# Values and sums of two quads of heads interleaved in the attention of a small conv-attention-experts network

## The chip, the cores and the metric

The kernel runs on one core of a Trainium2 chip. The time is device microseconds (us) of one execution, from start to end of the program on that core; a run of the kernel gives one such time, and the median of several is shown. A profile comes from one further execution with its own time.

## The reference, cut to what matters

```python
x = _L0_conv_ref(x, ...)                       # filter in the Fourier domain of the channels, 1x1 conv, gelu
t = _to_tokens(x)                              # 32 images x 196 tokens x 256 channels
t = t + _L1_attn_ref(_ln_t(t), ...)            # 16 heads of 16 channels
t = t + _L1_ffn_ref(_ln_t(t), ...)             # 8 experts, the best 2 per token, and a shared one

def _L1_attn_ref(x, ...):
    q, k, v = ...                              # from x @ w_qkv + b_qkv
    q = _layernorm(q, q_scale, q_bias)
    k = _layernorm(k, k_scale, k_bias)
    attn = jnp.einsum('bhnd,bhmd->bhnm', q, k) / jnp.sqrt(jnp.float32(D))
    attn = jax.nn.softmax(attn, axis=-1)
    out = jnp.einsum('bhnm,bhmd->bhnd', attn, v)
    out = out.transpose(0, 2, 1, 3).reshape(B, N, C)
    return out @ w_proj + b_proj
```

The change lies in the last three lines of the attention (the product with the values, the division by the sum of the exponentials, the projection) and in when the shared expert's weights are split into two halves of 16 bits each.

## The kernel before, in words

**Stages.** The 32 images are taken as 16 pairs of images; a pair has 392 tokens and is numbered `a = 2*j + u`. `attention` (L112) does all pairs: the filter and the conv, attention, the router and the shared expert. `experts` (L1216) then does the routed experts; the change does not touch it.

**The order of work.** `schedule` (L256) writes one order for all engines, and each engine fills the steps with its own part. Two *fronts* (pair 0, then pair 1) come first, with nine steps each (`front(s, ...)`, s = 0 to 8): 0 the transform, 1 the conv, 2 and 3 mean and variance, 4 and 5 queries and keys, 6 values, 7 and 8 the normalisation of queries and keys. Behind each of them stood `shared_weights(u)`. Then comes one `iteration` per pair: 16 *rounds*, and between them the front of the pair two further on, the row maxima of the next pair (`tile`, 16 of them, on rounds 5 to 13), the router of the pair before (`post`), and the shared expert of an earlier pair (`turns`, `slices`, `results`). After round 15 comes the *tail*: `rounds(16)`, `tail(0)`, front step 8, `tail(1)`. Pairs 4 to 11 run in a hardware loop, two per turn; the others are written out. Every engine works strictly in its own order and waits on semaphores.

**A round of attention.** TensorE writes the scores of 4 heads (a *quad*) for half of an image's tokens into `SC[0]`; ScalarE writes their exponentials into `PR` (L686); TensorE multiplies them by `V` (L1133). `V` has 32 columns per head: 16 of values and 16 of ones. So the product fills 32 rows of `AV` per head, 16 of sums over values and 16 that all hold the sum of the exponentials. Four rounds fill `AV[:, 0, 0:392]`: an even quad in the columns 0 to 195, an odd one in 196 to 391.

**The division.** After rounds 3, 7, 11 and 15 (in `rounds` at s = 4, 8, 12, 16, quarter k = 0 to 3) VectorE reads this twice: a shuffle that puts the sums beside the values (`OS`, L885), and a plain copy (`OC`, L887), which frees `AV` for the next quads. ScalarE turns `OS` into its inverse by a logarithm and an exponential (`inverse`, L671). VectorE multiplies `OC` and `OS` into `ON` (`quarter`, L870), three rounds later, and for the last quarter in the tail. In `ON` half of the 128 rows hold nothing of use, and the projection meets them with rows of zeros in `WP`; so it needs 4 chunks of 128 rows, one per quad (`project`, L1138): chunks 0 and 1 ahead of the last `ON`, 2 and 3 behind it, for both halves `m` of the channels. VectorE adds bias and residual from `AV` into `T2` (L908), and TensorE transposes for the next stages only behind that (`turns`, L1157).

**Values.** GpSimd adds the bias to the values and writes them into `V` in one operation (`values`, L482), in the tail of the iteration before.

**Shared weights.** The buffer `SW` is the room of `PR`, so the first exponential of pair 0 waits until both splits are done (`act.wait_ge(sw_lo, 2)`, L681). A split is a scaling on ScalarE (L590), a cast to 16 bits on VectorE (L743) and a subtraction on GpSimd (L480); SP loads the second weights into `SW` once the first are split (L412).

Of the kernel before, what the change touches and what calls it, by code (L numbers as in the profile page):

```python
# [63 lines left out]


def build(nc, x, filt, cst, conv_wT, conv_b, wqkT, bqk, qk_sb, wv, bv, wp, bp,
          gate, w1, b1, w2, b2, tab, token_row, out):
    entry_d = nc.dram_tensor("entry_d", [GROUPS * P, 2], F32).ap()
    ws_d = nc.dram_tensor("ws_d", [NE, 2, 2, P, CT * FF], F16).ap()
    rows_t = nc.dram_tensor("rows_t", [SHARED * SLOTS, C], F32).ap()  # L70
    with ExitStack() as whole:
        keep = Kept(whole, nc)
        attention(nc, keep, entry_d, ws_d, rows_t, x, filt, cst, conv_wT, conv_b, wqkT, bqk, qk_sb, wv, bv, wp, bp,
                  gate, w1, b1, w2, b2, tab, token_row, out)
        experts(nc, keep, entry_d, ws_d, rows_t, b1, b2, out)


# [32 lines left out]


def attention(nc, keep, entry_d, ws_d, rows_t, x, filt, cst, conv_wT, conv_b, wqkT, bqk, qk_sb, wv, bv, wp, bp,  # L112
              gate_w, w1, b1, w2, b2, tab, token_row, out):

    ctx = ExitStack()
    with ctx:
# [6 lines left out]
        def sem(name):  # L123
            return ctx.enter_context(nc.semaphore(name))
# [8 lines left out]
        QKS = sb("QKS", [P, 4])  # L133
        WV = sb("WV", [P, CT, C])
        BV = sb("BV", [TT, C])
        WP = sb("WP", [P, 4, C])
        BP = sb("BP", [P, CT])

        T = sb("T", [P, CT, 4 * NT])
# [28 lines left out]
        PRA = sb("PR", [P, 3, 2 * NT])  # L168
        PR = [PRA[0:TT, i, :].rearrange("p (h i n) -> p h i n", h=2, i=2) for i in range(3)]
        SW = PRA[:].rearrange("p a n -> p (a n)")[:, 0:WN]  # L170
        OS = [sb(f"OS{i}", [P, 2, HW]) for i in range(2)]
        OC = [sb(f"OC{i}", [P, 2, HW]) for i in range(2)]
        ON = sb("ON", [P, 4, NT])
        EPS = sb("EPS", [P, 2])
        FILL = sb("FILL", [P, C])
        WC = [sb(f"WC{i}", [P, WCH]) for i in range(2)]
# [63 lines left out]
        st_done, ex_done, pv_done, o_evac = sem("st_done"), sem("ex_done"), sem("pv_done"), sem("o_evac")  # L240
        mx_set, eps_set, rd_done = sem("mx_set"), sem("eps_set"), sem("rd_done")
        div_done, proj_done, t2_done = sem("div_done"), sem("proj_done"), sem("t2_done")
        sums_ready, o_copied = sem("sums_ready"), sem("o_copied")
        xs_turned, xs_evac, trb_done, y_out = sem("xs_turned"), sem("xs_evac"), sem("trb_done"), sem("y_out")
        hs_done, hg_done, hhs_done, hls_done = sem("hs_done"), sem("hg_done"), sem("hhs_done"), sem("hls_done")
        ys_done, ys_evac = sem("ys_done"), sem("ys_evac")
# [9 lines left out]
        def schedule(eng, front, rounds, tile, centre, tail, post, shared_weights, turns, slices, results,  # L256
# [58 lines left out]
            for u in range(2):  # L315
                for s in range(9):
                    if s in HALF_AT.values():
                        half(s, 0, u)
                    front(s, 0, u)
                    if s == 1:  # L320
                        close()
                    if u == 1 and s in FIRST_TILES:
                        for t in FIRST_TILES[s]:
                            tile(t, 0, 0)
                    if u == 1 and s == 7:
                        centre(0, 0)
                shared_weights(u)
            iteration(0, 0)
            iteration(0, 1)
            iteration(1, 0)  # L330
# [10 lines left out]


        FIRST = 1
        N_IN = 16

        block = ctx.enter_context(nc.Block())

# [1 line left out]
        def _(sp):  # L349
            for dst, src in ((K[:], cst), (CW, conv_wT), (CB[:], conv_b), (WQT, wqkT), (BQ[:], bqk),  # L350
# [2 lines left out]
                             (TKN[:], token_row[:, 0:COMBOS])):  # L353
                sp.dma_start(dst, src).then_inc(consts_in, 16)
            sp.dma_start(BV[:], bv.partition_broadcast(TT)).then_inc(consts_in, 16)
            sp.dma_start(SB1[:], b1[:, NE, :]).then_inc(consts_in, 16)
            sp.dma_start(SB2[:], b2[NE * C:NX * C].partition_broadcast(TT)).then_inc(consts_in, 16)

# [109 lines left out]
        def _(pool):  # L468
# [13 lines left out]
            def values(j, u):  # L482
                a = 2 * j + u
                pool.wait_ge(v_evac, a + 1)
                if isinstance(a, int) and a < 2:
                    pool.wait_ge(vones_set, 2)
                    pool.wait_ge(consts_in, N_IN * 16)
                else:
                    pool.wait_ge(pv_done, STEPS * (a - 1) + FIRST)
                nc.gpsimd.tensor_tensor(V[u][:, :, :, 0:HD], VS[:].rearrange("p t (h d) -> p t h d", d=HD),  # L490
                                        BV[:].rearrange("p (o h d) -> p o h d", o=1, d=HD)
                                        .to_broadcast([TT, COMBOS, HEADS, HD]), ALU.add).then_inc(v_set, 1)

            def tail(i, j, u):
                if i == 0 and not (isinstance(j, int) and 2 * (j + 1) + u >= PAIRS):
# [85 lines left out]
        def _(act):  # L581
# [88 lines left out]

            def inverse(a, k):  # L671
                act.wait_ge(o_evac, 4 * a + k + 1)
                sums = OS[k % 2][:].rearrange("p i n -> p (i n)")
# [44 lines left out]
        def _(dve):  # L718
# [103 lines left out]
            def front(s, j, u):  # L822
# [19 lines left out]
                                            .to_broadcast([P, CT, NT]), ALU.mult).then_inc(xn_done, 1)  # L842
                if s == 6:
                    dve.wait_ge(v_done, a + 1)
                    wait(dve, v_set, a)
# [24 lines left out]
            def quarter(a, k):  # L870
                img, b = divmod(k, 2)
                dve.wait_ge(rd_done, 8 * a + 2 * k + 2 + FIRST)
                if k == 0:
                    dve.wait_ge(proj_done, 2 * a + FIRST)
                dve.wait_ge(o_copied, 4 * a + k + 1)
                nc.vector.tensor_tensor(ON[:, 2 * b:2 * b + 2, img * HW:(img + 1) * HW], OC[k % 2][:], OS[k % 2][:],
                                        ALU.mult).then_inc(div_done, 1)

            def rounds(s, j, u):
                a = 2 * j + u  # L880
                if s % 4 == 0 and s > 0:
                    k = s // 4 - 1
                    dve.wait_ge(pv_done, STEPS * a + s + FIRST)
                    dve.sem_inc(sums_ready, 1)
                    nc.vector.stream_shuffle(OS[k % 2][:].rearrange("p i n -> p (i n)"), AV[:, 0, 0:NT],  # L885
                                             [HD + i % HD for i in range(32)]).then_inc(o_evac, 1)
                    nc.vector.tensor_copy(OC[k % 2][:].rearrange("p i n -> p (i n)"), AV[:, 0, 0:NT]).then_inc(o_copied, 1)  # L887
                if s % 4 == 3 and s > 4:
                    quarter(a, s // 4 - 1)
                if s in LOW_AT:  # L890
                    low_half(4 * a + LOW_AT.index(s), LOW_AT.index(s))
# [77 lines left out]
        def _(pe):  # L969
# [144 lines left out]
            def rounds(s, j, u):  # L1114
                a = 2 * j + u
                if s < STEPS:
                    img, quad, kt = s // 8, s // 2 % 4, s % 2
                    if s == 0:
                        pe.wait_ge(max_in[u], 32 * (j + 1))
                    pe.wait_ge(ex_done, STEPS * a + s + FIRST)  # L1120
                    scores(SC[0], KS[u], QS[u], 2 * quad, img * HW + kt * TT, img * HW, STACK + 1, st_done)
                if s > 0:
                    p = s - 1
                    img, quad, kt = p // 8, p // 2 % 4, p % 2
                    if p == 0:
                        pe.wait_ge(v_set, a + 1)
                    if p == 0:
                        pe.wait_ge(t2_done, 2 * a + FIRST)
                    elif p % 4 == 0:
                        pe.wait_ge(o_copied, 4 * a + p // 4)  # L1130
                    pe.wait_ge(ex_done, STEPS * a + s + FIRST)
                    for h in range(4):
                        mm = nc.tensor.matmul(AV[32 * h:32 * h + 32, 0, quad % 2 * HW:(quad % 2 + 1) * HW],  # L1133
                                              V[u][:, 2 * img + kt, 4 * quad + h, :], PR[p % 3][:, h % 2, h // 2, :],
                                              start=(kt == 0), stop=(kt == 1), tile_position=(0, 32 * h))
                    mm.then_inc(pv_done, 1)

            def project(m, quads):  # L1138
                for q in quads:
                    mm = nc.tensor.matmul(AV[:, m, 0:NT], WP[:, q, m * P:(m + 1) * P], ON[:, q, :],  # L1140
                                          start=(q == 0), stop=(q == 3))
                return mm

            def tail(i, j, u):
                a = 2 * j + u
                if i == 1:
                    pe.wait_ge(div_done, 4 * a + 3 + FIRST)
                    if not (isinstance(a, int) and a < 2):
                        pe.wait_ge(ys_evac, 2 * a - 2)
                    project(1, (0, 1))  # L1150
                    pe.wait_ge(o_copied, 4 * a + 4)
                    project(0, (0, 1))
                    pe.wait_ge(div_done, 4 * a + 4 + FIRST)
                    project(1, (2, 3)).then_inc(proj_done, 1)
                    project(0, (2, 3)).then_inc(proj_done, 1)

            def turns(i, c):  # L1157
                if i == 0:
# [397 lines left out]
```

## Time and profile before

| | |
|---|---|
| median of 3 runs | 2059.79 us (2059.73 to 2061.41) |
| profiled execution, its own time | 2053.59 us |
| its span | 2051.8 us |
| TensorE matmuls, busy | 1784.0 us (87%) |
| VectorE, busy | 1218.3 us (59%) |
| ScalarE, busy | 916.7 us (45%) |
| GpSimd, busy | 851.8 us (42%) |
| granted clock of TensorE, mean share of the full one | 0.947 |

PE is TensorE's matmul, PEld its weight load, DVE VectorE, ACT ScalarE, POOL GpSimd, SP the queue that issues most transfers. A name such as `ON<-OC,OS` says what an instruction writes and reads; L876 is line 876 of the kernel. In square brackets stands the idle time of the engine just before, and what ended it. Matmuls are pipelined, so their durations overlap.

### The profile page before, as it was taken

To read this page: it belongs to the slowest core of one execution; us is meant where nothing else is said; L and a number is where in the kernel's file an instruction comes from. 1 tells how busy PE (TensorE), PEld (TensorE's weight loads), DVE (VectorE), ACT (ScalarE), POOL (GpSimd) and SP (SyncE) were. 2 spreads that over 40 slices of the span, in tenths; PEclk is the share of its full clock that TensorE was granted. 3 is DMA by queue.
4 is the path that set the end of the run, shared out by engine and by line. 5 is a ranking of instruction groups with operands and counts; after the bars stand their busy time and mean duration, and the time that the engine had idled before them with its cause. 6 is when DMAs were issued, how large, how long until landed. Compare 5 with 4: busy or idle time off the path is not lost. (4 is left out here: it accounts for less than half of the span.)

```text
span 2051.8 us, 44500 instructions
## 1 busy us (share of the span) xinstructions
PE 1784.0 (87%) x14280; PEld 1222.8 (60%) x14280; DVE 1218.3 (59%) x2874; ACT 916.7 (45%) x1526; POOL 851.8 (42%) x947
## 2 busy tenths in 40 slices
PE   4657789899889888888889988886899999999997
PEld 2223345455445445454555555555799989989996
DVE  1344657657657566565576576453566666666665
ACT  1224445545545545545545444542344444444443
POOL 1211132532532533523424523452455555555554
PEclk7768899999999999999999998998999999999999
DMA  3304322332432322323314314216532323222222
GB/s 116 79 18 93 86 64 73 90 77 69 90 81 65 86 70 69 91 64 77 94 48 95 73 50 86 55 29 241 178 51 44 50 49 46 49 49 46 49 49 41
DMA packets 125996, 150.12 MB, mean 73 GB/s; under 512 B 18958, under 2 KB 105026, under 8 KB 125504
## 3 DMA queue, kind: packets, MB, share of 16 engines
q1 hardware_dynamic: 99808, 117.50, 22.0%
q0 software_dynamic: 25792, 29.87, 9.0%
q8 instruction: 79, 1.29, 0.3%
q10 hardware_dynamic: 288, 1.22, 0.2%
q14 instruction: 29, 0.24, 0.0%
HBM read 90.79 MB, written 58.19 MB: 73 GB/s over the span
## 5 line engine op out<-in xcount | busy, mean ns | idle before, releaser
L686 ACT ACTIVATE PR<-SC 98x784 f32<-98x784 f32 x256 | 210.8, 823 | 412.9 <-PE SC L1093 404.2
L1300 ACT ACTIVATE H<-hp,B1E 128x256 f32<-128x256 f32 x448 | 212.3, 474 | 337.7 <-PE hp L1437 337.0
L866 DVE TENSOR_REDUCE MX<-SC 98x4 f32<-98x784 f32 x256 | 249.2, 974 | 105.5 <-PE SC L1093 105.1
L1437 PE MATMUL hp<-XT,W1H 128*128 128x256 f16 x1792 | 298.9, 274 | 1.9 <-SPq L1285 1.9
L1437 PE MATMUL hp<-XT,W1L 128*128 128x256 f16 x896 | 245.4, 274 | 0.0
L1447 PE MATMUL yp<-W2H,HH 128*128 x896 | 245.1, 274 | 0.0
L1447 PE MATMUL yp<-W2L,HH 128*128 x896 | 245.0, 273 | 0.0
L1447 PE MATMUL yp<-W2H,HL 128*128 x896 | 245.0, 273 | 0.0
L1336 DVE TENSOR_TENSOR HL<-H,HH 128x256 f16<-128x256 f32 x448 | 191.3, 427 | 15.5
L1397 POOL DMA_INDIRECT out<-Y,DEST x112 | 183.5, 1638 | 31.7 <-issue 17.5
L517 POOL TENSOR_TENSOR LO<-QC,HI 128x784 f16<-128x784 f32 x32 | 58.3, 1821 | 320.2 <-DVE HI L858 320.2
L1437 PEld LDWEIGHTS hp<-XT,W1H 128*128 x1792 | 176.1, 98 | 23.2 <-issue 2.1
L1093 PE MATMUL SC<-KS,QS 48*98 48x196 f16 x1024 | 97.8, 271 | 79.0 <-DVE MX L866 76.9
L1202 PE MATMUL AV<-S2H,HHS 128*98 128x256 f16 x512 | 145.9, 285 | 5.9 <-DVE HLS L952 3.0
L1133 PE MATMUL AV<-PR,V 98*32 98x196 f32 x2048 | 143.0, 352 | 8.8 <-ACT PR L686 8.8
L1093 PEld LDWEIGHTS SC<-KS,QS 48*98 48x98 f16 x1024 | 43.7, 122 | 173.5 <-DVE MX L866 103.4
L1341 DVE SCALAR_TENSOR_TENSOR Y<-yp,B2E 128x256 f32<-128x256 f32 x112 | 42.4, 420 | 176.2 <-PE yp L1447 176.2
L530 POOL TENSOR_TENSOR XR<-XNT,XR 98x1024 f16<-98x1024 f32 x16 | 34.1, 2129 | 263.8 <-DVE XR L812 263.8
L1189 PE MATMUL F<-XC,S1H 128*128 128x392 f16 x512 | 131.0, 338 | 13.3 <-ACT RQ L634 11.3
L553 POOL DMA_INDIRECT entry_d<-ENTRY,SLOT x128 | 125.0, 976 | 40.4 <-issue 40.4
L1202 PE MATMUL AV<-S2L,HHS 128*98 128x256 f16 x512 | 141.4, 276 | 0.0
L1202 PE MATMUL AV<-S2H,HLS 128*98 128x256 f16 x512 | 141.4, 276 | 0.0
(181 smaller groups left out, 3696.9 us busy)
## 6 DMA issues: line engine op xcount, KB each, us to landing
WC<-in_w SPq DMA_DIRECT2D x64, 256.0 KB, 4.5
FL<-in_filt SPq DMA_DIRECT2D x16, 588.0 KB, 7.3
QS<-split_d SPq DMA_DIRECT2D x96, 98.0 KB, 4.0
KS<-split_d SPq DMA_DIRECT2D x96, 98.0 KB, 5.1
ws_d<-WCH_H SPq DMA_DIRECT2D x64, 128.0 KB, 1.8
ws_d<-WCH_L SPq DMA_DIRECT2D x64, 128.0 KB, 1.9
X<-in_x SPq DMA_DIRECT2D x16, 392.0 KB, 6.3
split_d<-HI SPq DMA_DIRECT2D x16, 392.0 KB, 3.4
```

The lines of the kernel that those rows point to most:

```text
L553: nc.gpsimd.indirect_dma_start(entry_d, bass.IndirectOffsetOnAxis(ap=SLOT[:, k:k + 1], axis=0), ENTRY[:, c, i, 1:3], None).then_inc(sent, 16)
L686: nc.scalar.activation(PR[s % 3].rearrange("p h i n -> p h (i n)"), SC[0][0:TT, :, 0:NT], ACT.Exp, scale=HD ** -0.5).then_inc(ex_done, 1)
L866: nc.vector.tensor_reduce(MX[:, 0:2, 2 * pp:2 * pp + 2, combo], SC[1][0:TT, :, 0:NT].rearrange("p h (i n) -> p h i n", i=2), AX.X, ALU.max ...
L1093: mm = nc.tensor.matmul(slot[0:TT, hh, i * HW:(i + 1) * HW], lhs[r, pair0 + i, at:at + TT], rhs[r, pair0 + i, width:width + HW], start=Tru ...
L1133: mm = nc.tensor.matmul(AV[32 * h:32 * h + 32, 0, quad % 2 * HW:(quad % 2 + 1) * HW], V[u][:, 2 * img + kt, 4 * quad + h, :], PR[p % 3][:, ...
L1189: mm = nc.tensor.matmul(F[:, f % 2, 0:NT], w[:, at], XT[:, x, :], start=(k == 0 and w is S1H and x == k), stop=(k == CT - 1 and w is S1L))
L1202: mm = nc.tensor.matmul(AV[0:TT, 1, t % 2 * C:(t % 2 + 1) * C], h[:, f, t * TT:(t + 1) * TT], w[:, f * C:(f + 1) * C], start=(f == 0 and h ...
L1300: nc.scalar.activation(H[f % 4][:], hp[f % 4][:, 0:SLOTS], ACT.Gelu, bias=bias[:, f:f + 1], scale=1.0 / WSCALE).then_inc(gelu_done, 1)
L1336: nc.vector.tensor_tensor(HL[:, f, :], H[f % 4][:], HH[:, f, :], ALU.subtract).then_inc(hl_done, 1)
L1397: nc.gpsimd.indirect_dma_start(out, bass.IndirectOffsetOnAxis(ap=DEST[:, u, s:s + 1], axis=0), Y[u][:, s, :], None, compute_op=ALU.add).th ...
L1437: mm = nc.tensor.matmul(hp[f % 4][:, 0:SLOTS], w[:, at], XT[:, x, :], start=(k == 0 and w is w1h and x == k), stop=(k == CT - 1 and w is w1l))
L1447: mm = nc.tensor.matmul(yp[s][:, 0:C], h[:, f, s * P:(s + 1) * P], w[:, at], start=(f == 0 and h is HH and w is w2h), stop=(f == FT - 1 an ...
```

## The change

`V` keeps 32 columns per head, but for the heads of an odd quad the ones come first and the values behind them. So even quads leave values in the rows 0 to 15 of each 32 of `AV` and sums in 16 to 31, and odd quads the other way round. VectorE makes one tile of values from both (`OC`, 128 rows x 196) and one of sums (`SUMS`) by two copies and two copies under the constant mask `ODD` (a new input, [128, 196] of 32 bits), and then shuffles the sums to their values (`OS`). The order is: copy of the odd half, copy of the even half, two predicated copies, of which the second frees `AV`, then the shuffle. `inverse` and `quarter` work on 196 columns in place of 392, `ON` and `WP` have 2 chunks in place of 4, `project` has 4 matmuls in place of 8, and GpSimd writes `V` in four operations in place of one. `shared_weights(0)` moves to the first front, behind step 5, and `shared_weights(1)` to the second front, behind step 4 and its tiles.

```diff
-        WP = sb("WP", [P, 4, C])
+        WP = sb("WP", [P, 2, C])
...
+        SUMS = sb("SUMS", [P, HW])
+        OS = [sb(f"OS{i}", [P, HW]) for i in range(2)]
+        OC = [sb(f"OC{i}", [P, HW]) for i in range(2)]
+        ON = sb("ON", [P, 2, NT])
+        ODD = sb("ODD", [P, HW], U32)
...
-                shared_weights(u)
+                    if (u, s) in ((0, 5), (1, 4)):
+                        shared_weights(u)
...
+            sp.dma_start(ODD[:], odd).then_inc(consts_in, 16)
...
-                nc.gpsimd.tensor_tensor(V[u][:, :, :, 0:HD], VS[:].rearrange("p t (h d) -> p t h d", d=HD),
-                                        BV[:].rearrange("p (o h d) -> p o h d", o=1, d=HD)
-                                        .to_broadcast([TT, COMBOS, HEADS, HD]), ALU.add).then_inc(v_set, 1)
+                for q in range(4):
+                    nc.gpsimd.tensor_tensor(quads[:, :, q, :, q % 2 * HD:(q % 2 + 1) * HD], vs[:, :, q],
+                                            bias[:, :, q].to_broadcast([TT, COMBOS, 4, HD]), ALU.add).then_inc(v_set, 1)
...
-                nc.vector.tensor_tensor(ON[:, 2 * b:2 * b + 2, img * HW:(img + 1) * HW], OC[k % 2][:], OS[k % 2][:],
+                nc.vector.tensor_tensor(ON[:, b, img * HW:(img + 1) * HW], OC[k % 2][:], OS[k % 2][:],
                                         ALU.mult).then_inc(div_done, 1)
...
-                    dve.sem_inc(sums_ready, 1)
-                    nc.vector.stream_shuffle(OS[k % 2][:].rearrange("p i n -> p (i n)"), AV[:, 0, 0:NT],
-                                             [HD + i % HD for i in range(32)]).then_inc(o_evac, 1)
-                    nc.vector.tensor_copy(OC[k % 2][:].rearrange("p i n -> p (i n)"), AV[:, 0, 0:NT]).then_inc(o_copied, 1)
+                    even, odd_quad = AV[:, 0, 0:HW], AV[:, 0, HW:NT]
+                    nc.vector.tensor_copy(SUMS[:], odd_quad).then_inc(picked, 1)
+                    nc.vector.tensor_copy(OC[k % 2][:], even).then_inc(picked, 1)
+                    dve.wait_ge(picked, 12 * a + 3 * k + 1)
+                    dve.sem_inc(picks_ready, 1)
+                    nc.vector.copy_predicated(SUMS[:], ODD[:], even).then_inc(picked, 1)
+                    dve.wait_ge(picked, 12 * a + 3 * k + 2)
+                    dve.sem_inc(picks_ready, 1)
+                    nc.vector.copy_predicated(OC[k % 2][:], ODD[:], odd_quad).then_inc(o_copied, 1)
+                    dve.wait_ge(picked, 12 * a + 3 * k + 3)
+                    dve.sem_inc(picks_ready, 1)
+                    nc.vector.stream_shuffle(OS[k % 2][:], SUMS[:],
+                                             [(i + HD) % 32 for i in range(32)]).then_inc(o_evac, 1)
...
-                                          start=(q == 0), stop=(q == 3))
+                                          start=(q == 0), stop=(q == 1))
...
-                    project(1, (0, 1))
+                    project(1, (0,))
                     pe.wait_ge(o_copied, 4 * a + 4)
-                    project(0, (0, 1))
+                    project(0, (0,))
                     pe.wait_ge(div_done, 4 * a + 4 + FIRST)
-                    project(1, (2, 3)).then_inc(proj_done, 1)
-                    project(0, (2, 3)).then_inc(proj_done, 1)
+                    project(1, (1,)).then_inc(proj_done, 1)
+                    project(0, (1,)).then_inc(proj_done, 1)
```

## Rows read from the trace of the kernel before

**Rows 1.** Windows: stretch, length, busy us per engine (instructions), TensorE clock, DMA share, GB/s.

```profile
438.78:515.95 77.17, 69.31 (x527) 39.64 (x527) 49.66 (x94) 39.35 (x63) 30.32 (x28) 0.98 0.32 77
515.95:591.74 75.79, 67.80 (x527) 39.20 (x527) 49.84 (x94) 39.46 (x63) 30.51 (x28) 1.00 0.36 80
```

**Rows 2.** Timeline of one tail: start, duration (us), engine, line, operation, shapes, [idle before].

```profile
515.82 0.59 DVE L885 STREAM_SHUFFLE OS<-AV 128x392 f32<-128x392 f32 x1
...
515.95 2.90 PE L1140 MATMUL AV<-ON,WP 128*128 128x392 f32 x8 [0.61 <-DVE YS L960]
...
516.79 2.34 POOL L490 TENSOR_TENSOR V<-VS,BV 98x1024 f32<-98x1024 f32 x1
...
517.44 0.90 ACT L661 ACTIVATE RQ<-F,EPS 128x784 f32<-128x784 f32 x1
517.56 1.99 DVE L876 TENSOR_TENSOR ON<-OC,OS 128x392 f32<-128x392 f32 x1 [0.71 <-ACT OS L676]
...
519.48 0.96 DVE L851 TENSOR_TENSOR QC<-QC,RQ 128x784 f32<-128x784 f32 x1
...
519.61 2.90 PE L1140 MATMUL AV<-ON,WP 128*128 128x392 f32 x8 [0.76 <-DVE ON L876]
...
522.65 0.63 DVE L908 SCALAR_TENSOR_TENSOR T<-AV,BP,T 128x392 f32<-128x392 f32 x1 [0.35 <-PE AV L1140]
...
523.34 0.52 PE L1168 MATMUL AV<-IDH,XR 98*128 98x98 f16 x8 [0.53 <-DVE T L908]
```

**Rows 3.** Timeline of round 8 of one pair.

```profile
1189.45 0.59 DVE L885 STREAM_SHUFFLE OS<-AV 128x392 f32<-128x392 f32 x1
...
1190.41 0.41 DVE L789 TENSOR_REDUCE RK<-A 98x32 f32<-98x256 f32 x1
...
1192.38 0.37 PE L1093 MATMUL SC<-KS,QS 48*98 48x196 f16 x4 [0.24 <-DVE MX L866]
```

**Rows 4.** Timeline of the second front's beginning.

```profile
82.44 4.05 POOL L480 TENSOR_TENSOR S1L<-PR,S1H 128x2048 f16<-128x2048 f32 x1
...
82.99 3.93 DVE L832 TENSOR_TENSOR G<-G,RQ 128x392 f32<-128x392 f32 x1
...
98.38 0.17 PEld L1093 LDWEIGHTS SC<-KS,QS 48*98 48x98 f16 x4 [1.10 <-DMA KS<-split_d]
...
101.09 2.38 PE L997 MATMUL F<-G,K 128*128 128x392 f32 x4 [0.32 <-POOL G L509]
```

**Rows 5.** Timeline of the first rounds, one engine's answer after another.

```profile
156.53 0.82 ACT L686 ACTIVATE PR<-SC 98x784 f32<-98x784 f32 x1 [7.24 <-POOL S2L L480]
...
159.62 3.27 SPq L401 DMA_DIRECT2D KS<-split_d  x6
...
169.35 0.37 PE L1093 MATMUL SC<-KS,QS 48*98 48x196 f16 x4
171.95 1.58 PE L997 MATMUL F<-T,K 128*128 128x392 f32 x4 [2.22 <-POOL T L505]
```

**Rows 6.** Timeline of the tail of pair 14, which has no front.

```profile
1286.66 5.50 PE L1140 MATMUL AV<-ON,WP 128*128 128x392 f32 x16 [0.41 <-DVE YS L960]
...
1288.23 0.57 DVE L876 TENSOR_TENSOR ON<-OC,OS 128x392 f32<-128x392 f32 x1 [0.71 <-ACT OS L676]
```

**Rows 7.** Groups by form, ScalarE: busy us, mean ns | idle before.

```profile
L676 ACT ACTIVATE OS<-OS 128x392 f32<-128x392 f32 x64 | 33.9, 530 | 2.0
```

**Rows 8.** One line's instructions: duration ns min/median/max, first and last start.

```profile
L517 POOL TENSOR_TENSOR LO<-QC,HI x32: 1666/1760/2585, 76.0 to 1228.0; 128x784 f16<-128x784 f32 x32
```

**Rows 9.** Page, part 6: issues, KB each, median us to landing.

```profile
KS<-split_d SPq DMA_DIRECT2D x96, 98.0 KB, 5.1
```

**Rows 10.** Timeline of a stalled tail.

```profile
602.66 0.29 PE L1168 MATMUL AV<-IDH,XR 98*128 98x98 f16 x3 [2.71 <-issue]
```

**Rows 11.** Windows around that stall, columns as in rows 1.

```profile
600.10:603.50 3.40, 0.84 (x5) 0.62 (x5) 0.00 (x0) 0.90 (x2) 2.91 (x4) 1.00 0.74 238
603.50:606.90 3.40, 3.40 (x16) 1.17 (x15) 0.00 (x0) 1.12 (x2) 2.61 (x3) 0.50 0.35 24
```

More of the change, by code:

```diff
@@ L66, in build @@
 def build(nc, x, filt, cst, conv_wT, conv_b, wqkT, bqk, qk_sb, wv, bv, wp, bp,
-          gate, w1, b1, w2, b2, tab, token_row, out):
+          gate, w1, b1, w2, b2, tab, token_row, odd, out):
     entry_d = nc.dram_tensor("entry_d", [GROUPS * P, 2], F32).ap()
@@ L73, in build @@
         attention(nc, keep, entry_d, ws_d, rows_t, x, filt, cst, conv_wT, conv_b, wqkT, bqk, qk_sb, wv, bv, wp, bp,
-                  gate, w1, b1, w2, b2, tab, token_row, out)
+                  gate, w1, b1, w2, b2, tab, token_row, odd, out)
         experts(nc, keep, entry_d, ws_d, rows_t, b1, b2, out)
@@ L112, in attention @@
 def attention(nc, keep, entry_d, ws_d, rows_t, x, filt, cst, conv_wT, conv_b, wqkT, bqk, qk_sb, wv, bv, wp, bp,
-              gate_w, w1, b1, w2, b2, tab, token_row, out):
+              gate_w, w1, b1, w2, b2, tab, token_row, odd, out):
     ctx = ExitStack()
@@ L170, in attention @@
         SW = PRA[:].rearrange("p a n -> p (a n)")[:, 0:WN]
-        OS = [sb(f"OS{i}", [P, 2, HW]) for i in range(2)]
-        OC = [sb(f"OC{i}", [P, 2, HW]) for i in range(2)]
-        ON = sb("ON", [P, 4, NT])
+        SUMS = sb("SUMS", [P, HW])
[3 more added lines that the diff above has]
+        ODD = sb("ODD", [P, HW], U32)
         EPS = sb("EPS", [P, 2])
@@ L242, in attention @@
         div_done, proj_done, t2_done = sem("div_done"), sem("proj_done"), sem("t2_done")
-        sums_ready, o_copied = sem("sums_ready"), sem("o_copied")
+        picked, picks_ready, o_copied = sem("picked"), sem("picks_ready"), sem("o_copied")
         xs_turned, xs_evac, trb_done, y_out = sem("xs_turned"), sem("xs_evac"), sem("trb_done"), sem("y_out")
@@ L343, in attention @@
         FIRST = 1
-        N_IN = 16
+        N_IN = 17
         block = ctx.enter_context(nc.Block())
@@ L489, in values @@
                     pool.wait_ge(pv_done, STEPS * (a - 1) + FIRST)
-                nc.gpsimd.tensor_tensor(V[u][:, :, :, 0:HD], VS[:].rearrange("p t (h d) -> p t h d", d=HD),
-                                        BV[:].rearrange("p (o h d) -> p o h d", o=1, d=HD)
-                                        .to_broadcast([TT, COMBOS, HEADS, HD]), ALU.add).then_inc(v_set, 1)
+                quads = V[u][:].rearrange("p t (q h) w -> p t q h w", h=4)
+                vs = VS[:].rearrange("p t (q h d) -> p t q h d", q=4, d=HD)
+                bias = BV[:].rearrange("p (o q h d) -> p o q h d", o=1, q=4, d=HD)
+                for q in range(4):
+                    nc.gpsimd.tensor_tensor(quads[:, :, q, :, q % 2 * HD:(q % 2 + 1) * HD], vs[:, :, q],
+                                            bias[:, :, q].to_broadcast([TT, COMBOS, 4, HD]), ALU.add).then_inc(v_set, 1)
             def tail(i, j, u):
@@ L672, in inverse @@
                 act.wait_ge(o_evac, 4 * a + k + 1)
-                sums = OS[k % 2][:].rearrange("p i n -> p (i n)")
+                sums = OS[k % 2][:]
                 nc.scalar.activation(sums, sums, ACT.Ln).then_inc(rd_done, 1)
@@ L844, in front @@
                     dve.wait_ge(v_done, a + 1)
-                    wait(dve, v_set, a)
+                    wait(dve, v_set, 4 * a)
                     nc.vector.tensor_copy(VS[:].rearrange("p (a b) c -> p a (b c)", a=2), F[0:TT]).then_inc(v_evac, 1)
@@ L1125, in rounds @@
                     if p == 0:
-                        pe.wait_ge(v_set, a + 1)
+                        pe.wait_ge(v_set, 4 * a + 4)
                     if p == 0:
@@ L1519 @@
     wpj = np.asarray(L1_attn_w_proj)
-    wp = np.zeros((4, 4, 32, C), wpj.dtype)
-    wp[:, :, :HD] = wpj.reshape(4, 4, HD, C)
+    wp = wpj.reshape(2, 2, 4, HD, C).transpose(0, 2, 1, 3, 4)
     qk = np.stack([np.tile(np.asarray(v), P // HD) for v in
@@ L1538 @@
         "bv": bqkv[2 * C:],
-        "wp": wp.reshape(4, P, C).transpose(1, 0, 2),
+        "wp": wp.reshape(2, P, C).transpose(1, 0, 2),
         "bp": tiles(L1_attn_b_proj),
@@ L1547 @@
         "token_row": np.arange(TOK, dtype=np.float32).reshape(NTT, TT).T,
+        "odd": np.broadcast_to(np.arange(P, dtype=np.uint32)[:, None] // HD % 2, (P, HW)),
     }
```

## The prediction

> **What bounds the kernel now.** I read the stretches first: from one tail of a pair to the next (a tail is the end of a pair's sixteen rounds, where the projection stands) TensorE is busy 67.80 of 75.79 us [rows 1]. It runs its program in order, so the question for every saved matmul is whether TensorE or somebody it waits for sets the pace just there. The timeline of one tail answers it [rows 2]; the same pattern stands in 14 of the 16 tails. The first half of the projection begins 0.61 us late, on the addition that frees the other half of `AV`. The second half begins 0.76 us late, on the last `ON`. That `ON` took 1.99 us, because it stood behind GpSimd's `V<-VS,BV` of 2.34 us. After it VectorE normalises the keys of the next pair (519.48 on) and only then adds the two halves of `T2`. The first transposes after the tail, L1168, wait for the second of them, 0.53 us. So at the tail a chain of VectorE, ScalarE and GpSimd ends last: TensorE is behind it by only 0.35 us, the wait of the second `T2` for the projection. In the middle of a pair, at round 8, TensorE waits 0.24 us for a row maximum (MX) [rows 3], again VectorE. At the start two stalls are large: 3.93 us in one addition of the second front [rows 4], and a first exponential that comes 7.24 us late [rows 5].
>
> **Projection, 4 chunks to 2.** Four products of 392 columns less per pair: half of 2.90 + 2.90 us [rows 2], 2.90 us a pair, 46 us in all. That is the gain if TensorE ends last. At the 14 regular tails I count from the start of the shuffle, 515.82. The `ON` ahead of it has half the columns. A product in SBUF takes 0.57 us at 392 columns [rows 6] and 0.96 at 784 [rows 2], 1.0 ns a column, so it is 0.20 shorter and the picks begin at 515.62. The old order needed 0.59 us to the sums. The new order puts two copies and two predicated copies ahead of the shuffle. Shuffle and copy of 392 columns follow one another at 0.48 us (0.96 for both, [rows 3]), so 196 columns follow at 0.28; four of them and a shuffle of 0.39 (0.59 less 0.20) end at 515.62 + 1.12 + 0.39 = 517.13. ScalarE's logarithm and exponential take 0.53 each at 392 columns [rows 7] against 0.90 at 784 [rows 2]: 0.9 ns a column, so 0.36 each at 196, and they end at 517.9, against 517.5 before. Behind them in ScalarE's queue stand the two steps of the key's root, 0.90 and about 0.86, so the root is there at 519.75, and VectorE's key product starts at 519.8 in place of 519.48. GpSimd's value write, now four pieces (2.35 us together, up to 3 with their fixed costs), is over by then. From the key product to the second `T2` passed 3.17 us with 0.35 of waiting: 519.8 + 2.82 = 522.6 against 522.65. So the saved TensorE time turns into waiting, but for 0.1 us: 14 x 0.1 = **-1.4 us**. Bounds for one tail are +0.4 (value pieces that alternate with VectorE and push it back) and -0.5; the top, all 2.90, is a rival below.
>
> At the last two tails there is no next front and no value write. There `ON` is done 2.14 us after the projection's start and the projection runs on to 5.50 [rows 6]: TensorE ends last. New: `ON` at about 2.45 (by the same 0.3 us as above), the second half 1.45 behind it, 3.95 in place of 5.45: -1.5 each, **-3.0 us**.
>
> **Picks in the middle of a pair.** Two reads of `AV`, 0.96 us [rows 3], become five operations of 196 columns, 5 x 0.28 = 1.40, and up to 0.1 for the waits between them. At round 8 VectorE has no gap from the picks to the maximum that TensorE waits for, so all of this is on the path: +0.55, less 0.1 because the `ON` just ahead is shorter (the next operation there waits for ScalarE, and gets no more of it). I take **0.45 x 12 pairs = +5.4 us**. No row shows a predicated copy. Its bounds: no dearer than a plain copy and without waits, 0.3; twice the price, 1.0 (12 us in all). At rounds 4 and 12 VectorE waits for others behind the picks, so I count nothing there; if that cover were gone, it would be the same 0.45 again.
>
> **Shared weights beside the fronts.** The first split moves from behind the first front to its key projection, where VectorE and GpSimd wait for TensorE for some 6 us; GpSimd's 4.05 us then end before the values are needed. It takes with it ScalarE's scaling, VectorE's cast and, in SP's queue, the wait for the split and the reload of 1 MB, which pass ahead of the stores of the split queries and keys. In its new place that wait ends some 10 us before those stores can issue. What goes: the addition of 3.93 us, of which 3.4 was standing behind GpSimd [rows 4]. What is late next: the first tile of maxima, which waits for the key stack's transfer. That depends on the low half of the second front half, which gains at most 0.9 (GpSimd's subtraction took up to 2.585 beside the cast and 1.67 without, [rows 8]). So the tile comes at 97.4, its maximum ends about 1.4 later (no longer behind `XC`), a second tile follows, and the product of 101.09 starts at about 99.1: **-2.0 us** (0 to -3.4).
>
> The second split leaves the first round. Exponential 0 then follows its scores, at about 147.5 in place of 156.53, and TensorE's next products come 8 us sooner. What is late next: tile 0 of the second pair, at 169.35. Its key stack is issued until about 162.4 [rows 5] and lands 5.1 us later [rows 9], at 167.5; 0.9 off for the subtraction that no longer meets the cast gives 166.7. Behind it the mean at 171.95 waited 2.22 us for `T`; now `T` is long there and the mean starts at 167.0. Saved: **-4.9 us** (-2 to -8).
>
> Constants: one more transfer on SP, but 256 KB of `WP` go and 98 KB of `odd` come: 0, within 0.4.
>
> **What the waiting does to the clock.** The new tail has 1 us of idle TensorE ahead of the second half and some 2.7 ahead of the transposes, with 1.45 + 1.45 + 0.35 us of work in the 7 us between. Before, three of the 14 tails had such a hole, a stall of 2.0 to 2.7 us at L1168; one is shown: busy 0.84 of 3.40 us, and in the next 3.40 us the clock was granted at half, 1.2 GHz [rows 10, 11]. All three were followed by half clock; of the nine others from 363 us on, whose single waits stay under 0.8 us, one was. One stretch at half clock costs 77.17 - 75.79 = 1.38 us a pair (0.98 against 1.00, [rows 1]). I take 8 further such stretches, as part of them will fall into the wait itself: **+11 us** (0 to 14 x 1.38 = 19).
>
> The Trainium skill, TensorE: Matmul & The Clock Gate, section "A second HAM failure mode: psum-queue depth-cycling", says that short idle times between groups of matmuls, when frequent, let the clock swing between its two levels. By that rule every regular tail would pay, +19 in place of +11, and the time would be 2073; the trace agrees as far as the three stalled tails go.
>
> **Sum.** -1.4 - 3.0 + 5.4 - 2.0 - 4.9 + 11 = +5.1 us. On the profiled execution, 2053.59 us (span 2051.8), that is 2058.7; its 2053.59 is 6.2 below the median of the runs, 2059.79, and on that the forecast is **2065 us**.
>
> **Rivals.**
> - *The clock holds.* The same sum without +11 is -6: 2054. For it: the three holes before were longer than most single waits of the new tail, and tails with two waits of 0.6 to 0.8 us kept the clock. Against: the new tail is over half idle. It decides from less than about 5 further stretches at half clock on.
> - *TensorE bounds the tail.* If `T2` came early enough, each of 14 tails would give 2.9: -41 - 3.0 + 5.4 - 6.9, 2014. For it: TensorE is the busiest engine, and `T2` does wait for it. Against: by 0.35 us only [rows 2].
> - *Picks dear, clock down in every tail.* +12 and +19: -1.4 - 3 + 12 - 6.9 + 19 = +20, 2080.
> - *The moved splits give nothing*, because the key stacks' transfers land no sooner and every later step waits for them: 2065 + 6.9 = 2072.
>
> **Chances.** Forecast 0.45 (own range 2057 to 2073), clock holds 0.27, TensorE bounds 0.08, both dear 0.12, splits give nothing 0.08. The range 2050 to 2079 leaves out the third and about half of the fourth. A measurement of this kernel tells 0.2%, 4.1 us, from no change: faster than 2055.7 are two thirds of the clock case and the third, 0.26; slower than 2063.9 are a good half of the forecast, and the last two, 0.47; between them 0.27.
>
> **What would show it.** In the profile after: L1140 with 128 records in place of 256 and about 46 us; L1168 waiting for `T2` some 2 to 3 us at each tail; `T2` itself within 0.4 us of its place; the tile behind round 8's picks waiting about 0.7 us for MX; no POOL operation beside L832, exponential 0 right behind its scores and tile 0 waiting for the key stack; and more of the loop at half clock. The forecast is wrong if the loop's pair takes under 75 us (then the tail was TensorE's) or the granted clock stays where it was.

## The result, and the profile after

The changed kernel takes 2045.41 us (median of 9 runs, 2032.77 to 2050.40) against 2059.79 us (9 runs, 2049.38 to 2062.47): a ratio of 0.993, with an interval of 0.9903 to 0.9957, so some 14 us or 0.7% faster. The forecast was 2065, 2050 to 2079: it missed, on the other side. The profiled execution of after is the fastest of its nine (2032.77 us, span 2031.0); against 2053.59 that is 20.8 us, more than the medians differ, and terms are compared with that in mind. Part of it is the luck of this execution: from the last pair's last shuffle to the first product of the experts it takes 74.7 us, where before takes 79.9 and the other traces 75 to 85, whatever the kernel.

The profile's page of the kernel after, part 1:

```profile
PE 1740.8 (86%) x14152; PEld 1195.7 (59%) x14152; DVE 1199.5 (59%) x3066; ACT 895.9 (44%) x1526; POOL 853.9 (42%) x995
```

TensorE has 43 us less work than before (1784.0). Two neighbouring pairs of after, in the columns of [rows 1]:

```profile
509.44:585.33 75.89, 65.44 (x519) 37.60 (x520) 49.18 (x107) 38.06 (x63) 30.95 (x31) 1.00 0.35 80
585.33:662.76 77.43, 67.04 (x519) 38.01 (x520) 49.21 (x107) 38.05 (x63) 30.77 (x31) 0.98 0.33 79
```

At full clock a pair takes 75.89 us where it took 75.79 [rows 1], with 2.4 us less of TensorE's work in it. So in a quiet pair (one at full clock, without a stall) the change gives nothing, as forecast. The tail shows why (timeline, columns as in [rows 2]):

```profile
663.54 0.38 DVE L902 STREAM_SHUFFLE OS<-SUMS 128x196 f32<-128x196 f32 x1
663.68 0.93 PE L1156 MATMUL AV<-ON,WP 128*128 128x392 f32 x2 [0.16 <-DVE OC L899]
...
664.63 0.90 ACT L668 ACTIVATE RQ<-F,EPS 128x784 f32<-128x784 f32 x1
664.75 0.36 DVE L883 TENSOR_TENSOR ON<-OC,OS 128x196 f32<-128x196 f32 x1 [0.83 <-ACT OS L683]
665.17 1.58 PE L1156 MATMUL AV<-ON,WP 128*128 128x392 f32 x4 [0.56 <-DVE ON L883]
...
666.44 0.97 DVE L858 TENSOR_TENSOR QC<-QC,RQ 128x784 f32<-128x784 f32 x1 [1.33 <-ACT RQ L670]
...
668.66 1.15 DVE L924 SCALAR_TENSOR_TENSOR T<-AV,BP,T 128x392 f32<-128x392 f32 x2
...
669.87 0.52 PE L1184 MATMUL AV<-IDH,XR 98*128 98x98 f16 x8 [2.81 <-DVE T L924]
```

The projection ends at 666.75, 1.9 us before VectorE comes to `T2`, which no longer waits for it; until both additions are done, TensorE stands 2.81 us. And one tail in which the program jumps back to the head of its loop:

```profile
591.62 0.37 PE L1109 MATMUL SC<-QS,KS 49*98 49x196 f16 x4 [2.30 <-issue]
...
592.44 0.52 PE L1184 MATMUL AV<-IDH,XR 98*128 98x98 f16 x8 [0.45 <-DVE T L924]
```

Here TensorE stands 2.30 us for nothing that the profile shows, as in [rows 10], but the transposes start 6.33 us after the shuffle (586.11), as they do in the tail above: the stall costs nothing. It has room because TensorE comes to it sooner: the projection ends 4.3 us after VectorE's first read of `AV`, where it took 6.7 [rows 2]. TensorE's waits, first of the kernel before, then after (us in total, times, longest):

```profile
PE AV L1168 <- issue: 6.9, 3, 2.7
PE AV L1168 <- DVE T L908: 6.5, 12, 0.8
```

```profile
PE AV L1184 <- DVE T L924: 30.5, 14, 2.9
...
PE SC L1109 <- issue: 7.4, 3, 2.6
```

Twelve waits for `T2` of 0.8 us at most became fourteen, ten of them of 2.7 to 2.9 us; the three stalls are still there, but they lie inside this wait.

Round 8 after, to be read beside [rows 3]:

```profile
552.09 0.35 DVE L892 COPY SUMS<-AV 128x196 f32<-128x196 f32 x1
552.36 0.35 DVE L893 COPY OC<-AV 128x196 f32<-128x196 f32 x1
552.62 0.36 DVE L896 COPY_PREDICATED SUMS<-ODD,AV 128x196 f32<-128x196 uint32 x1
552.89 0.37 DVE L899 COPY_PREDICATED OC<-ODD,AV 128x196 f32<-128x196 uint32 x1
...
553.17 0.37 DVE L902 STREAM_SHUFFLE OS<-SUMS 128x196 f32<-128x196 f32 x1
...
555.45 0.37 PE L1109 MATMUL SC<-KS,QS 48*98 48x196 f16 x4 [0.59 <-DVE MX L873]
```

The five operations follow one another at 0.27 us, predicated or not, and TensorE waits 0.59 for the maximum in place of 0.24.

### The profile page after: what moved, and what is told of

Same layout as the page of the kernel before. It is cut to its first block and busy times, and to the rows that moved or that the text cites. A ratio compares the mean times of both kernels' runs of the same rounds, so it can differ in the third digit from the quotient of the medians.

```text
span 2031.0 us, 44705 instructions
## 1 busy us (share of the span) xinstructions
PE 1740.8 (86%) x14152; PEld 1195.7 (59%) x14152; DVE 1199.5 (59%) x3066; ACT 895.9 (44%) x1526; POOL 853.9 (42%) x995
## 5 line engine op out<-in xcount | busy, mean ns | idle before, releaser
L524 POOL TENSOR_TENSOR LO<-QC,HI 128x784 f16<-128x784 f32 x32 | 53.8, 1683 | 311.7 <-DVE HI L865 311.7
```

## The experiments

Each was timed in the same series as the kernel before; the ratio is to that. They fall into four series, beside that of the result above; a difference between kernels of two series goes by their ratios. The last column is the granted clock of TensorE, the median of the runs; before has 0.942 to 0.945 in the four series, after 0.942. What the clock is worth can be estimated from the nine runs of after: from 2032.77 us at 0.949 to 2050.05 at 0.938, some 1.6 us for each 0.001.

| kernel | median us (runs) | ratio, 95% interval | clock |
|---|---|---|---|
| before, splits moved | 2050.90 (12) | 0.9966, 0.9941 to 0.9992 | 0.9465 |
| after, splits put back | 2048.87 (12) | 0.9979, 0.9954 to 1.0004 | 0.941 |
| before, written out | 2033.38 (6) | 0.9884, 0.9839 to 0.9930 | 0.9485 |
| before, one jump | 2051.53 (12) | 0.9954, 0.9928 to 0.9981 | 0.942 |
| after, written out | 2051.32 (12) | 0.9960, 0.9932 to 0.9989 | 0.938 |
| before, splits moved, written out | 2035.17 (6) | 0.9889, 0.9859 to 0.9918 | 0.9465 |
| after, hole filled | 2045.74 (12) | 0.9941, 0.9915 to 0.9967 | 0.946 |
| after, hole filled, written out | 2043.25 (11) | 0.9931, 0.9908 to 0.9954 | 0.941 |
| after, predicated copies twice | 2083.78 (6) | 1.0142, 1.0094 to 1.0190 | 0.9335 |
| after, T2 first | 2019.31 (6) | 0.9819, 0.9779 to 0.9859 | 0.9425 |
| before, T2 first | 2069.67 (12) | 1.0071, 1.0039 to 1.0103 | 0.940 |
| after, T2 first, written out | 2006.83 (5) | 0.9760, 0.9733 to 0.9787 | 0.948 |

The second table has the stretch from a pair's last shuffle to the next pair's first, from the starts of the shuffles in each trace. It holds the tail, the jump and, mostly, the half clock that follows. Pairs 2 to 12; the program jumps back behind pairs 5, 7 and 9.

| kernel | at the jumps | mean of the eight others | shortest |
|---|---|---|---|
| before | 25.13, 27.03, 27.31 | 20.77 | 19.88 |
| before, splits moved | 25.65, 25.70, 27.16 | 22.50 | 20.95 |
| before, one jump (pair 7) | 27.24 | 21.65 | 19.91 |
| after | 21.46, 21.46, 19.92 | 21.57 | 19.76 |
| after, hole filled | 25.18, 24.66, 21.53 | 20.94 | 19.75 |
| after, T2 first | 19.80, 19.24, 22.42 | 18.65 | 17.34 |

**The two parts apart.** Each part of the change was undone in turn.

```diff
+                    if (u, s) in ((0, 5), (1, 4)):
+                        shared_weights(u)
-                shared_weights(u)
```

> The kernel before with one part of the change alone: the two splits of the shared weights stand beside the first two fronts. Theory 1, the parts add up as the forecast has them (-2.0 and -4.9): 2053 us against 2060, the first projection of the trace starts at about 209 us of the span in place of 216.0. Theory 2, the starting stretch explains the whole gain (first projection at 201, as after the change): 2045. Theory 3, the key stacks' transfers hold everything back: 2060.

> The kernel after with the splits put back behind the two fronts, so that the interleaving is left alone. Theory 1, the parts add: 2052 us, the interleaving alone is worth 7 to 8 us; theory 2, all of it is the start: 2060; theory 3, the moved splits give nothing: 2045. Theory 4, the interleaving gains by swallowing the stalls of 2.0 to 2.7 us that three tails of the kernel before show, and the half clock behind them: in this trace no tail takes more than 3.1 us over the shortest from the last shuffle to the next pair's first picks, where three of before take 5.3 to 7.4 us more.

The moved splits alone give 7 us (0.34%, 0.08 to 0.59), what the forecast had for them; the interleaving alone gives 4 to 7, which is not clear of no change (0.9954 to 1.0004 for after with the splits put back), but well apart from the 12 slower of the forecast (its 5.1 plus the 6.9 of the splits). Theory 4 holds but for 0.1 us: without the splits' move the three jump tails took 19.93, 23.08 and 21.45, and the longest of the eleven lies 3.2 above the shortest. The start after, with what the forecast named (timeline, one engine's answer after another):

```profile
76.66 0.57 DVE L839 TENSOR_TENSOR G<-G,RQ 128x392 f32<-128x392 f32 x1
...
90.10 0.56 PE L1109 MATMUL SC<-KS,QS 48*98 48x196 f16 x4 [1.64 <-DMA KS<-split_d]
...
139.14 0.82 ACT L693 ACTIVATE PR<-SC 98x784 f32<-98x784 f32 x1 [1.33 <-PE SC L1109]
...
157.99 0.56 PE L1109 MATMUL SC<-KS,QS 48*98 48x196 f16 x4 [9.18 <-DMA KS<-split_d]
```

The addition of [rows 4] is down from 3.93 to 0.57; the exponentials no longer wait for the split [rows 5]; and both tiles 0 now wait for the key stack, as the forecast had it. The first shuffle comes 13 us sooner (152.5 on the mean of the eight traces with moved splits and picks done once, 165.8 of the five without), and most of that is given back at the last of these waits: tile 0 behind it comes 5.6 us sooner (162.1 against 167.7), and so does the last shuffle of the first pair (207.2 against 212.8). One trace alone would have misled here: the five without the move lie between 207.7 and 218.3, before itself at 215.2.

**The jump.** The three stalled tails of [rows 10] are every second pair, as many as the loop over pairs 4 to 11 jumps back.

```diff
-            with eng.Fori(2, PAIRS // 2 - 2) as j:
+            for j in range(2, PAIRS // 2 - 2):
                 iteration(j, 0)
                 iteration(j, 1)
```

> The kernel before with the loop over the eight middle pairs written out, so that its program no longer jumps back three times. Theory E, the three stalls of 2.0 to 2.7 us at L1168 (tails 591, 751 and 911, every second pair) stand at the jump: these tails then take what the others take, 21 us on the mean in place of 26.5, and the time falls by some 15 us, to 2042. Theory F, the stalls belong to something else (a transfer, the place in time): they stay, 2057; and if a longer program has to be fetched, others come, up to 2075.

> The kernel after with the same loop written out. Theory E: its three stalls lie inside the wait for T2 already, so nothing is left to win: within 4 us of 2045, and with the run above the interleaving and the moved splits together are worth 0 to 5 us only once neither kernel jumps back. Theory F: as the run above, the same shift for both.

Before gains 23 us. After seems to lose 6, but the intervals of the two ratios (0.9903 to 0.9957 in the loop, 0.9932 to 0.9989 written out) overlap. TensorE's waits in the kernel before written out have no line for L1168 and "issue" any more:

```profile
PE AV L1168 <- DVE T L908: 7.9, 15, 0.8
```

Two of its neighbouring pairs (windows):

```profile
668.02:743.30 75.28, 67.73 (x526) 39.27 (x526) 49.75 (x94) 39.34 (x63) 30.36 (x28) 1.00 0.33 80
743.30:821.61 78.31, 70.91 (x526) 41.00 (x526) 49.73 (x94) 39.34 (x63) 30.36 (x28) 0.96 0.31 77
```

To tell the jump from what else a loop costs, the loop went over the same pairs in two turns of four:

```diff
-            with eng.Fori(2, PAIRS // 2 - 2) as j:
-                iteration(j, 0)
-                iteration(j, 1)
+            with eng.Fori(1, PAIRS // 4 - 1) as q:
+                for h in range(2):
+                    iteration(2 * q + h, 0)
+                    iteration(2 * q + h, 1)
```

> The kernel before with its loop over the same eight pairs in two turns of four pairs in place of four turns of two, so that it jumps back once, behind pair 7, in place of three times; waits and addresses come from registers as before. Theory E, each jump costs a third of the 23 us that writing the loop out gave: a stall over 2 us at L1168 in one tail (the one near 750 us) and none in the tails of pairs 5 and 9, and about 2041 us. Theory R, the loop costs because its waits and addresses come from registers: no gain, 2057, and three stalled tails.

```profile
PE AV L1169 <- issue: 2.1, 1, 2.1
```

One stall is left, in the tail of pair 7 (27.24 us); the tails of pairs 5 and 9 take 20.17. The time falls by 9.5 us (3.9 to 14.8), short of the expected 16. By the second table a jump of before costs 26.5 - 20.8 = 5.7 us, stall and half clock behind it, and two of them 11. The loop has a second price: a quiet pair takes 75.79 us in it and 75.28 written out, 4 us over eight pairs. Three jumps and this make 21 of the 23 us. The Trainium skill, Runtime: NRT & Kernel Launch, section "Instruction fetch mechanics", says that a taken branch whose target lies outside the part of the program already fetched stalls the engine until the target is there. The traces agree in number, with 3, 1 and 0 stalls of 2.0 to 2.7 us for 3, 1 and 0 jumps; that a fetch is what fills them, no row shows.

After has nothing to win at the jump: its jump tails (20.95 on the mean) are no longer than its others. The loop's second price it does pay: a quiet pair takes 75.89 us in the loop and 75.37 written out, so 4 us should have come back. What stands against them is the clock: 0.938 in the runs written out against 0.942, some 6 us by the estimate above. Why the clock is lower there stays open.

> The kernel before with its loop written out (2033 us) and the two splits beside the fronts. If the parts add, 2026; then the interleaving alone, in programs that do not jump back, is 2051 - 2026 = 25 us slower. If the moved splits give nothing here, 2033, and the interleaving is 18 slower.

2035: here the moved splits show no gain (its first pair ends at 212.0, with 130 us of half clock up to pair 2 against 116 without the move), though the intervals leave room for the 7 us. The interleaving alone, in programs that don't jump back, is then 2051.3 - 2035.2 = 16 us slower (14.6 by the ratios, whose intervals don't overlap). The forecast had 12 slower. The granted clock goes with it: 0.938 against 0.9465, some 14 us by the estimate above, so by it nearly all of the loss is clock, as the forecast had it. So what it said of the interleaving holds in a program without the jump, and fails in the loop.

**The clock.** Five products of 256 columns were put in the hole, the stretch ahead of the transposes in which TensorE waits for `T2` (their results aren't used).

```diff
                 if i == 0:
+                    if not (isinstance(c, int) and c > PAIRS - 4):
+                        pe.wait_ge(mt_evac, c + 3)
+                        for _ in range(5):
+                            nc.tensor.matmul(SC[1][:, 0, 0:C], WP[:, 0, 0:P], WV[:, 0, :], start=True, stop=True)
                     pe.wait_ge(pstep, PSTEPS * c + 1)
```

> The kernel after, with five further products of 256 columns on TensorE in each of 14 tails, between the scores of round 0 and the first transposes, into a bank that is free there (their results are not used). By 0.72 us for 392 columns they take about 0.47 each, 2.35 of the 2.82 us in which TensorE stands there. Theory C, the forecast's own: the hole lowers the clock. Then the half clock behind the tails goes, 61 us of it in the trace's twelve regular pairs fall to under 20, and the time by up to 16 us (what the tails took in all above the shortest of them), to about 2031. Theory I, the half clock comes whether or not TensorE stands in the tail: within 4 us of 2045 and 45 to 90 us of half clock in those pairs.

> The kernel after with its loop written out (2051 us) and the five further products of the filling run in the tail's hole; no jump back disturbs the comparison. In the trace without them seven of ten tails fall to half clock within 1.4 us of the hole's end (7.5 to 7.8 us after the shuffle, the transposes at 6.4) and take 22.87 us in place of 19.75. Theory C, the hole calls this half clock: with the hole filled these stretches go, and the time falls by 14 x 2/3 x 3.1 = 29 us at most, to 2022, or by some 9, to 2042, if half clock comes later in the tail as often as in the kernel before written out (one tail in two, 2.85 us). Theory I, half clock comes anyway: 2051, and the stretches at 7 to 8 us stay.

In the loop the time does not change. The second table shows two effects against each other: the eight other tails are 0.6 us shorter each, and the three at the jump 2.8 longer, since the filling stands behind the stall there. The granted clock rises from 0.942 to 0.946. Written out, where there is no jump, the filling gives 8 us (6 by the ratios), near the smaller of theory C's numbers; the two intervals overlap, so the gain is likely and not sure. The clock rises from 0.938 to 0.941 there, a third of the way to the 0.9465 without the interleaving. One tail without and with the filling, from its last shuffle, in windows:

```profile
519.36:526.80 7.44, 3.88 (x21) 1.97 (x21) 4.04 (x9) 3.70 (x6) 5.00 (x6) 1.00 0.10 28
526.80:530.80 4.00, 4.00 (x18) 1.61 (x17) 0.00 (x0) 1.15 (x2) 3.51 (x4) 0.57 0.65 205
530.80:536.80 6.00, 4.79 (x56) 2.97 (x54) 2.96 (x5) 3.38 (x4) 4.58 (x5) 1.00 0.60 54
536.80:541.20 4.40, 4.40 (x23) 1.94 (x23) 0.06 (x1) 0.79 (x1) 1.91 (x2) 0.61 1.17 146
```

```profile
516.28:523.72 7.44, 6.24 (x31) 3.78 (x31) 4.04 (x9) 3.70 (x6) 5.00 (x6) 1.00 0.10 28
523.72:527.72 4.00, 4.00 (x35) 1.67 (x34) 0.82 (x1) 1.66 (x3) 3.51 (x4) 1.00 0.64 207
527.72:531.20 3.48, 2.27 (x29) 1.45 (x27) 2.14 (x5) 2.27 (x4) 2.56 (x4) 1.00 0.50 20
531.20:538.60 7.40, 7.40 (x34) 4.56 (x35) 0.79 (x3) 2.20 (x3) 3.65 (x4) 0.54 1.03 132
```

Without it TensorE is busy 3.88 of 7.44 us, and the clock is at half (1.2 GHz) for most of the next 4 us, and again later. With it the clock holds there, and is at half in one longer stretch 7 us on. The hole decides where the half clock begins; written out, most of it comes anyway: the eleven tails take 21.35 us on the mean in place of 21.74. That shows also in the kernel before with its splits moved: the eight tails away from the jump have no such hole, and half clock follows in all eight, 16 to 19 us behind the shuffle, where the one trace of before has it in three of the eight.

**Picks.** Both predicated copies were done twice, in the same order.

```diff
+                    nc.vector.copy_predicated(SUMS[:], ODD[:], even).then_inc(picked, 1)
+                    nc.vector.copy_predicated(OC[k % 2][:], ODD[:], odd_quad).then_inc(o_copied, 1)
```

> The kernel after, each of the two predicated copies done twice (the same result), some 0.29 us a copy, 0.57 a pick. Theory T, VectorE's chain ends last both at round 8 and in the tail: 0.57 x (13 + 14) = +15 us, 2060, and T2's second addition comes 0.5 to 0.6 us later after the projection's start. Theory P, TensorE bounds the tail: only round 8 pays, +7 us, 2053.

The second addition of `T2` comes 0.5 to 0.9 us later behind the projection's start and the shortest tail is 0.55 longer (20.44 in the loop's stretch): VectorE's chain bounds the tail. But the time rises by 38 us (44 by the ratios). Direct are some 20: 0.53 at round 8, 0.23 at round 12 and 0.55 in the tail, 1.3 in each of 15 pairs. The rest goes with the clock: 0.9335 in the runs against 0.942, some 14 us by the estimate above. How much of that the copies cause wasn't separated.

**T2 first.** If VectorE's order is what bounds the tail, exchanging two blocks in it must give the projection's saving back.

```diff
                 tail(0, j, u)
+                if sum_first:
+                    tail(1, j, u)
                 if ahead == 2:
                     for s in range(len(STAGE_AT), 9):
                         front(s, j + 1, u)
-                tail(1, j, u)
+                if not sum_first:
+                    tail(1, j, u)
```

> The kernel after, and VectorE adds the two halves of T2 ahead of the key normalisation of the next pair (the two blocks change places in VectorE's program). Theory T, the chain key root, key product, T2 ends last in the tail: T2's second addition is over some 4.8 us after the projection's start in place of 7.2, the first transposes start 2.4 us sooner in the 11 regular tails where nothing else stalls, and the time falls by about 27 us, to 2018. Theory P, TensorE's own products end last there: no change, 2045. Theory W, what is won comes back as a wait further on (the next mean, or the key stack's transfer for the next tiles, because the keys are normalised 1 us later): 2035 to 2045.

> The kernel before with the same exchange on VectorE. By theory T the second T2 waits for the projection already, 0.35 us a tail, so only that much is to be won: about 3 us, 2057. By theory P the same. If the exchange by itself is worth as much here as in the kernel after (20 us or more), the interleaving has nothing to do with it.

After: 2019.3, as theory T has it. Its tail (timeline):

```profile
656.42 1.17 DVE L927 SCALAR_TENSOR_TENSOR T<-AV,BP,T 128x392 f32<-128x392 f32 x2 [1.24 <-PE AV L1160]
...
657.51 0.96 DVE L861 TENSOR_TENSOR QC<-QC,RQ 128x784 f32<-128x784 f32 x1
657.65 0.52 PE L1188 MATMUL AV<-IDH,XR 98*128 98x98 f16 x8 [0.53 <-DVE T L927]
```

The transposes start 4.04 us after the shuffle (653.61) in place of 6.33, and `T2` waits for the projection. Before doesn't gain: its shortest tails stay at 19.9. It got 13 us slower. One reason stands in its waits, with a line that before doesn't have:

```profile
PE F L1193 <- ACT HS L711: 3.7, 6, 1.1
```

Behind the first shuffle of a quiet pair TensorE now waits 0.49 us for ScalarE's operation of the shared expert (`HS`), and the pair takes 75.97 us in place of 75.28. The same wait stands in after with `T2` first (0.49 us, three times): part of what is won comes back, as theory W had it. The granted clock, 0.940 against 0.945 in the same series, is worth some 8 us of the 13 by the estimate above; what lowers it stays open. In after, since the wait for `T2` is gone, the stall at the jump is on the path again: 1.9, 2.5 and, with half clock, 5.1 us above the shortest tail. Writing the loop out takes that away:

> The kernel after with T2 ahead of the key normalisation (2019 us) and its loop written out. The three tails at the jump took 19.2 to 19.8 us, and one 22.4 with half clock, where the shortest take 17.34: theory E has 2.1 x 3 = 6 us to win, up to 11 with the half clock, 2008 to 2013. If the written-out program costs the kernel 6 us as it did without the exchange: 2025.

2006.8, 2.4% (49 us) faster than the kernel before: the best of all.

## Why the prediction was wrong

- **Projection at the regular tails (-1.4):** held. The second `T2` starts 6.60 us after the projection in place of 6.71, and L1184 waits for it 2.7 to 2.9 us wherever the program doesn't jump.
- **Last two tails (-3.0):** held; the second `T2` starts 4.10 us after the projection in place of 5.54, -1.44 each.
- **Picks (+5.4):** right in place, a little too dear: from the picks at round 8 to those at round 12 a pair takes 16.88 in place of 16.48, +0.40, and from there to the tail 0.11 less.
- **Moved splits (-6.9):** about right on the mean of the first pair's end (-5.6) and in the run with them alone (-7, with 2 to 12 in its interval); not seen in the written-out pair of kernels.
- **The clock (+11):** of the right sign, and where nothing jumps nearer 14, by the estimate from the granted clock. Its cause is shown in part: written out, filling the hole gave back 6 to 8 us, not clear of the spread of the runs, and a third of the loss by the clock. The evidence was weak all the same: it rested on which tails of one execution were followed by half clock. Over the stretch of the second table it is not one of the nine others but four (pairs 3, 6, 12 and 13, from 10 to 18 us behind the shuffle), and with the splits moved it was all eight of eight. By the rule that the prediction took from the Trainium skill, TensorE: Matmul & The Clock Gate, section "A second HAM failure mode: psum-queue depth-cycling", every regular tail would pay. That isn't borne out: the hole is in the pair of 75.89 us above too, at full clock throughout.
- **The step that failed** is the same paragraph, "What the waiting does to the clock". It read the three stalls of 2.0 to 2.7 us only as a sample of what a hole does to the clock, and left them where they were. They and the new wait for `T2` end at the same transposes, so they don't add: the stall is over before `T2` is. In before the three jump tails take 26.5 us on the mean, in after 20.95, stall and the half clock behind it together: 5.5 x 3 = **-16.6 us** that no term of the sum and no rival held. With it the sum is 5.1 - 16.6 = -11.5, against -14 measured (-9 to -20 by the interval). The 16.6 come from one trace of each kernel; with 14 for the clock in place of 11 the sum is -8.5. So it meets the measurement to some 5 us and no better, and that -11.5 lies so near is in part luck.

What stays open: why the clock is lower when after is written out (6 us slower, if it is) and when before adds `T2` first (13 us slower), and what else than the hole lowers it in the interleaved kernel.

## What to carry to other kernels

When a change puts a new wait on the path, list the delays of other kinds that end at the same instruction, stalls of the program itself above all: two delays in front of one instruction cost the longer, not the sum. Count the waits for "issue" against the turns of the loop. Where a saving of an engine turns into waiting, look at what the other engine does ahead of the awaited operation: here moving two additions past three operations was worth 23 to 26 us behind the change, more than the change itself, and cost 13 without it. And look at the granted clock of all runs, not only at the profiled one.

## What the runs showed of the hardware

- A jump back stalled TensorE 2.0 to 2.7 us, and in all seven stalled tails of before and its two variants in the second table half clock began during the stall or within 1 us behind it; together 3.7 to 5.7 us a jump, against the other tails of the same trace.
- A copy under a mask from PSUM, 128x196, follows the one ahead at 0.27 us like a plain copy of this size.
- Neighbouring pairs of a written-out program, with the same work, take 75.28 or 78.31 us by turns, by half clock alone, and runs of one kernel in one series differ by up to 29 us (before, 2046.75 us at a granted clock of 0.948 to 2075.86 at 0.932). Half-clock stretches in one trace are no measure of a kernel.
